# A two-layer graph attention kernel on eight cores: one copy changes its engine, the block norms change their form on GpSimd, and layer 1's opening and closing are reordered

## The chip, the cores and the metric

The kernel runs on the eight cores of one Trainium2 chip. Each core computes one graph of the batch of eight, with no traffic between cores. The metric is the device time of the slowest core in microseconds (us), over several executions. Engines are named as in the profile: PE is TensorE, DVE is VectorE, ACT is ScalarE, POOL is GpSimd, SP is SyncE (here it only starts DMAs). Each engine runs its own instructions strictly in order, and waits on semaphores that other engines raise. All values are float32, except for masks in bfloat16; a float32 matmul shows as two records in the trace.

## The reference

Layer 0 is four-head attention over 1024 nodes of 128 features, with scores clipped to ±10 and absent edges at -10, an output projection, a residual, a norm with gamma and beta, a second residual and a second norm. Layer 1 is four-head attention with a masked softmax, a projection, a residual and a norm.

```python
def L0(x, adj):                                   # per graph: x (1024, 128), adj (1024, 1024)
    q, k, v = x @ Wq.T + bq, x @ Wk.T + bk, x @ Wv.T + bv        # 4 heads of 32
    s = clip(einsum(q, k) / sqrt(32), -10, 10); s = where(adj == 0, -10, s)
    out = (softmax(s) @ v) @ Wo.T + bo + x
    return (out - mean(out)) * rsqrt(var(out) + 1e-5) * gamma + beta
def L1(x, adj):
    s = where(adj == 0, -inf, einsum(q, k) / sqrt(32))
    return (nan_to_num(softmax(s)) @ v) @ wo.T + bo
x = layernorm(x + L0(x, adj))
x = layernorm(x + L1(x, adj))
```

## The kernel before

**Layer 0** goes through 16 steps `s`. The queries are in four blocks of 4, 2, 1 and 1 tiles of 128 (`BLOCKS`; "part" 0 to 3); a step has one block's queries and 512 columns' worth of (key tile, query) pairs per head. For a step, PE makes scores (`score0`, L433), DVE clips and masks them in two units of two heads (`clip`, L722), ACT takes the exponential (`exp0`, L972), PE sums over the keys with ones (`sums`, L449) and multiplies with the values (`mix0`, L468), ACT turns the sum into its inverse by a logarithm and an exponential (`log_sums`, `inverse_sums`, L978 and L982), DVE multiplies (`scale`, L731) and POOL adds the steps of a block (`add`, L1129). PE runs one step ahead with its scores: in iteration `s` it makes `score0(s + 1)`, `mix0(s - 1)` and `sums(s)`.

The small projections fit between, in an order written by hand: `FILLS` gives for each its name, its PSUM bank and the engine that copies it out. `K0.1` is keys 4 to 7 (`project_keys0`, L340), which steps from 4 on need; `mix0(0)` waits for its copy, since both are in bank 7.

A block that is done goes through its first norm (`O0.x`, residual, statistics on DVE at L744 and L750, `deviation` on ACT at L1033 and L1035, `affine`) and its second (`second_stats`, `normalise0`) into `x_tok`. For parts 0 and 1 POOL makes `affine` (L1139 to L1145: one tensor_scalar per tile, then the multiplication by gamma and the addition of x + beta, each over the whole block) and `normalise0` (L1152); DVE makes those of parts 2 and 3. DVE waits for POOL in `second_stats(part)`, which stands in its own order between step 13 and step 14 for part 0.

**The transition** follows. PE turns `x_tok` by a matmul with the identity (`turn_x1`, T1.0 to T1.3, L380), ACT copies it to `x1_t`, PE projects keys and queries (K1.x, Q1.x, L371) and values (V1.x, L367). `half_scores` (L484) are the first tile's queries with keys 0 to 3 and need only T1.0, K1.0 and Q1.0. `other_half_scores` (L492) need all keys. DVE masks them and takes the maximum (`half_mask_max` L796, `other_half_mask_max` L803).

**Layer 1** has 32 units (tile, head) in pairs `p`. For a pair PE makes scores (`score1`, L509), turns the probabilities of the pair before (`turn`, L527), and mixes an older one (`mix1`, L547, in two parts per query tile); DVE masks (`mask_max`, L813), ACT takes the exponential (L1010), and DVE and ACT copy what was turned (L825, L1020). `SLOTS` is the order in which results go through three PSUM banks; one waits for the copy of the third before it. Tiles are finished in `GROUPS` (0,2), (2,4), (4,6), (6,7), (7,8): POOL spreads the inverse sums, PE turns them (`turn_inverse`, R0 to R4, L563), DVE multiplies the mix by them (`norm_context`, L842), PE projects (`project_out1`, O0 to O4, L571), DVE adds the residual (L849), then statistics, deviation and `normalise1` (L862), and SP stores.

Of the kernel before, what the change touches and what calls it, by code (L numbers as in the profile page):

```python
# [91 lines left out]
def turn_slots():  # L92
# [11 lines left out]
    for p in range(3, PAIRS):  # L104
# [34 lines left out]
def build(nc):  # L139
# [16 lines left out]
    with ExitStack() as ctx:  # L156
# [130 lines left out]
        NORM_ORDER = [0, 1, 2, 4, 6, 3, 5, 7] + [2 * PARTS + g for g in range(len(GROUPS))]  # L287
# [40 lines left out]
        def _(pe):  # L328
# [45 lines left out]
            def turn_x1(part):  # L374
# [3 lines left out]
                for t in range(t0, t1):  # L378
                    pe.wait_ge(x1_made[part], t - t0 + 1)
# [17 lines left out]
            def project_last_out0(part):  # L397
# [188 lines left out]
            for s in range(STEPS):  # L586
# [44 lines left out]
            project1("Q1.0")  # L631
            fill("T1.1")
# [4 lines left out]
            half_scores()  # L637
# [4 lines left out]
            fill("Q1.1")  # L642
            project1("Q1.1")
# [4 lines left out]
            project1("K1.2")  # L648
# [614 lines left out]
```

## Time and profile before

| | |
|---|---|
| median of 3 runs | 168.97 us (168.55 to 171.72) |
| profiled execution | 169.53 us, span of its slowest core 167.7 us |
| spans of the eight cores | 164.1 to 167.7 us |
| busy, slowest core (core 5) | PE 147.4, DVE 128.6, ACT 118.7, POOL 51.4 us |

The span is from a core's first to its last instruction. The profile page is of core 5. Its 40 slices are 4.19 us each; a digit is the busy share in tenths:

```profile
PE   7857899999999747993878989999999999999890
...
DVE  1359697999999948667154899977989798979743
ACT  3266898899987947666132877888969986998522
POOL 7600035664553894995700000010002100210020
PEclk9999999999999995699555799999999999999997
```

PEclk is the TensorE clock that was granted, in tenths of the full one. Layer 0 fills slices 0 to 16, the transition 17 to 22, layer 1 the rest.

### The profile page before, as it was taken

How to read it: one execution, taken by the hardware profiler on the slowest of the kernel's cores; microseconds unless marked ns; L12 is line 12 of the kernel's file. 1: busy time of each engine (PE TensorE's matmuls, PEld its weight loads, DVE VectorE, ACT ScalarE, POOL GpSimd, SP SyncE). 2: the span in 40 equal slices, each digit the busy share in tenths (PEclk: the TensorE clock that was granted, in tenths of full speed). 3: DMA queues.
4: the chain of work that ended last, by engine and by line, in shares of the span. 5: the costliest groups of instructions: out<-in, count | busy, mean ns of one | idle time of the engine just before them, and what ended most of it. 6: DMA issues, size and time to landing. Idle time of an engine off the chain costs nothing. (4 is left out here: it accounts for less than half of the span.)

```text
span 167.7 us, 4190 instructions; the slowest of 8 cores (164.1 to 167.7 us)
## 1 busy us (share of the span) xinstructions
PE 147.4 (88%) x1660; PEld 84.8 (51%) x1660; DVE 128.6 (77%) x247; ACT 118.7 (71%) x209; POOL 51.4 (31%) x64
## 2 busy tenths in 40 slices
PE   7857899999999747993878989999999999999890
PEld 2431232233356326572332776767767677676660
DVE  1359697999999948667154899977989798979743
ACT  3266898899987947666132877888969986998522
POOL 7600035664553894995700000010002100210020
PEclk9999999999999995699555799999999999999997
DMA  4999980999300000000001000020000100010002
GB/s 138 235 148 127 255 149 0 150 140 157 62 4 0 4 0 4 0 2 8 8 7 44 2 0 4 0 63 4 2 4 0 35 0 4 2 35 0 0 4 62
DMA packets 8323, 7.80 MB, mean 47 GB/s; under 512 B 2416, under 2 KB 6512, under 8 KB 8304
## 3 DMA queue, kind: packets, MB, share of 16 engines
q0 software_dynamic: 4976, 3.93, 18.4%
q1 hardware_dynamic: 3328, 3.61, 7.7%
q8 instruction: 13, 0.21, 0.6%
q14 instruction: 6, 0.05, 0.1%
HBM read 10.42 MB, written 0.52 MB: 65 GB/s over the span
## 5 line engine op out<-in xcount | busy, mean ns | idle before, releaser
L722 DVE SCALAR_TENSOR_TENSOR stage<-psum,clip_mask 128x1024 f32<-128x1024 f32 x32 | 37.8, 1216 | 4.0 <-issue 2.0
L972 ACT ACTIVATE ring<-stage 128x1024 f32<-128x1024 f32 x32 | 33.7, 1053 | 10.1 <-DVE stage L722 10.1
L1010 ACT ACTIVATE stage<-stage,row_max 128x1024 f32<-128x1024 f32 x32 | 36.5, 1149 | 3.6 <-DVE row_max L803 3.0
L813 DVE CUSTOM_DVE_ANT_0 stage<-psum,bias_mask 128x1024 f32<-128x1024 f32 x28 | 33.2, 1221 | 5.4 <-issue 4.4
L527 PEld LDWEIGHTS psum<-ident,stage 128*128 128x128 f32 x256 | 28.2, 143 | 12.4 <-ACT stage L1010 9.1
L527 PE MATMUL psum<-ident,stage 128*128 128x128 f32 x256 | 32.9, 282 | 0.0
L1020 ACT ACTIVATE ring<-psum 128x512 f32<-128x512 f32 x34 | 18.4, 596 | 10.8 <-PE psum L527 10.8
L433 PE MATMUL psum<-q,k 32*128 32x128 f32 (+2 forms) x256 | 19.3, 420 | 4.9 <-DVE stage L722 4.6
L1129 POOL TENSOR_TENSOR context_sum<-context_sum,scaled 128x512 f32<-128x512 f32 x11 | 14.1, 1283 | 29.3 <-DVE scaled L731 29.1
L1166 POOL TENSOR_TENSOR spread_inv<-inv_sum,ones 128x256 f32<-128x256 f32 (+1 forms) x5 | 2.6, 527 | 65.0 <-DVE inv_sum L832 65.0
L825 DVE COPY ring<-psum 128x512 f32<-128x512 f32 x30 | 19.6, 685 | 1.7 <-PE psum L527 1.7
L468 PE MATMUL psum<-ring,v_tok 128*32 128x128 f32 (+2 forms) x256 | 18.0, 403 | 2.4 <-DVE scaled L731 1.5
L433 PEld LDWEIGHTS psum<-q,k 32*128 32x128 f32 x256 | 10.2, 202 | 18.3 <-DVE stage L722 16.5
L449 PE MATMUL psum<-ring,ones 128*32 128x512 f32 x128 | 17.7, 625 | 1.2 <-ACT v_tok L966 0.8
L547 PE MATMUL psum<-ring,v_tok 128*32 128x128 f32 x512 | 17.3, 276 | 0.0
L509 PE MATMUL psum<-k,q 32*128 32x512 f32 x56 | 16.7, 675 | 0.3 <-DMA q_moved<-q 0.2
L509 PE MATMUL psum<-k,q_moved 32*128 32x512 f32 x56 | 16.7, 675 | 0.0
L547 PEld LDWEIGHTS psum<-ring,v_tok 128*32 128x32 f32 x512 | 13.0, 109 | 3.0 <-ACT ring L1020 1.8
L978 ACT ACTIVATE inverse<-psum 128x512 f32<-128x512 f32 x16 | 9.4, 587 | 4.2 <-PE psum L449 4.1
L468 PEld LDWEIGHTS psum<-ring,v_tok 128*32 128x32 f32 x256 | 6.7, 116 | 9.1 <-DVE scaled L731 4.1
L731 DVE TENSOR_TENSOR scaled<-psum,inverse 128x512 f32<-128x512 f32 x13 | 8.9, 683 | 1.6 <-PE psum L468 1.6
L982 ACT ACTIVATE inverse<-inverse 128x512 f32<-128x512 f32 x16 | 9.9, 620 | 0.0
(104 smaller groups left out, 164.6 us busy)
## 6 DMA issues: line engine op xcount, KB each, us to landing
bias_mask<-adj POOLq DMA_DIRECT2D x1, 2048.0 KB, 16.9
clip_mask<-adj_t POOLq DMA_DIRECT2D x5, 256.0 KB, 12.9
c_in<-pack_c SPq DMA_DIRECT2D x1, 640.0 KB, 8.1
adj_int<-adj_t SPq DMA_DIRECT2D x1, 512.0 KB, 5.9
clip_mask<-adj_t POOLq DMA_DIRECT2D x1, 512.0 KB, 14.0
x_tok<-x SPq DMA_DIRECT2D x1, 512.0 KB, 11.4
b_in<-pack_b SPq DMA_DIRECT2D x1, 448.0 KB, 8.0
a_in<-pack_a SPq DMA_DIRECT2D x1, 386.5 KB, 3.0
```

The costliest lines, as they stand in the source:

```text
L433: mm = pe.matmul(pair_banks(2 * s + h // 2)[:, h % 2, at:at + width(s)], k0[rows, kt * P:(kt + 1) * P], q0[rows, queries(s)], start=True, ...
L449: mm = pe.matmul(bank(sum_bank(s))[HD * h:HD * (h + 1), :], ones[:, :], ring[:, 2 * (s % RING) + h // 2, h % 2 * HALF:(h % 2 + 1) * HALF], ...
L468: mm = pe.matmul(bank(mix_bank(s))[HD * h:HD * (h + 1), at:at + width(s)], v_tok[0][:, kt, HD * h:HD * (h + 1)], ring[:, 2 * (s % RING) + ...
L509: mm = pe.matmul(bank(2 * i + moved), q1[moved][rows, cols], k1[rows, moved * HALF:(moved + 1) * HALF], start=True, stop=True)
L527: mm = pe.transpose(slot_bank(f"T{u}.{c}")[:, t * P:(t + 1) * P], stage[:, u % STAGE, (4 * c + t) * P:(4 * c + t + 1) * P], ident[:, :])
L547: mm = pe.matmul(target[HD * h:HD * (h + 1), qt % 4 * P:(qt % 4 + 1) * P], v_tok[1][:, kt, HD * h:HD * (h + 1)], ring[:, (HEADS * qt + h) ...
L722: dve.scalar_tensor_tensor(out=stage[:, u % STAGE, :].rearrange("p (h n) -> p h n", h=2), in0=pair_banks(u), scalar=0.5, in1=mask_of(s)[:, ...
L813: dve.tensor_tensor_reduce(out=stage[:, u % STAGE, :], in0=psum[:, 2 * (u % 2):2 * (u % 2) + 2, :].rearrange("p b n -> p (b n)"), in1=bias ...
L825: dve.tensor_copy(ring[:, u % TURNED, c * HALF:(c + 1) * HALF], slot_bank(name)).then_inc(copied["dve"], 1)
L972: act.activation(ring[:, u % (2 * RING), :], stage[:, u % STAGE, :], ACT.Exp, scale=EXP_SCALE0).then_inc(l0_exped, 1)
L1010: act.activation(stage[:, u % STAGE, :], stage[:, u % STAGE, :], ACT.Exp, bias=row_max[:, u:u + 1], scale=-1.0, accum_out=row_sum[:, u:u + ...
L1020: act.activation(ring[:, u % TURNED, c * HALF:(c + 1) * HALF], slot_bank(name), ACT.Copy).then_inc(copied["act"], 1)
```

## The change

- `K0.1` is copied out by DVE, after the clips of step 1 (new `take_keys0` on DVE), instead of by ACT; PE projects it in iteration 0, right behind `V0.0`.
- POOL's `affine` subtracts the mean with one tensor_tensor over the block (the mean spread along the features), multiplies by gamma, and only then waits for the deviation, multiplies by it and adds x + beta. `normalise0` likewise has two passes. `deviation(1)` stands ahead of `log_sums` on ACT.
- One `fold` of POOL (L1156, 128 columns) is gone; `O0.3` makes one more matmul.
- On PE, `mix0(15)` and `O0.2` come ahead of T1.0, `half_scores` and `Q1.1` ahead of T1.1 and T1.2, `V1.0` ahead of `other_half_scores`. On DVE and ACT the small work of the norms is in another order, the copy of `V1.0` comes before `other_half_mask_max`, and the bias masks of tiles 2 and 3 are made between the last two `scale`.
- At the end, both halves of tile 6's mix come ahead of R3 and the last turnings, the last group's residual is added by PE (a matmul with the identity into the same bank), and its statistics and its last pass read PSUM. DVE's order follows.

```diff
 FILLS = (
-    [("K0.first", 6, "act"), ("Q0.0", 7, "dve"), ("K0.rest", 4, "act"), ("V0.0", 6, "act"), ("K0.1", 7, "act"),
+    [("K0.first", 6, "act"), ("Q0.0", 7, "dve"), ("K0.rest", 4, "act"), ("V0.0", 6, "act"), ("K0.1", 7, "dve"),
...
 def turn_slots():
...
-            if p == 2 * end + 1:
+            if p == 2 * end + 1 and g < 3:
                 slots.append((f"R{g}", "act"))
...
+    slots.append(("R3", "act"))
     turns(UNITS - 2)
     turns(UNITS - 1)
-    return slots + [("R4", "act"), ("O3", "dve"), ("O4", "dve")]
+    return slots + [("O3", "dve"), ("R4", "act"), ("O4", "dve")]
...
                 if name == "V1.0":
+                    pe.wait_ge(half_masked, 1)
+                if name == "V1.1":
                     pe.wait_ge(l1_masked, 2)
...
-                    pe.wait_ge(l0_folded, 5)
-                    pe.matmul(target, scaled[:, (STEPS - 2) % SCALED, 0:P], w_t["O0"], start=False, stop=False)
+                    pe.wait_ge(l0_folded, 4)
+                    for k in range(2):
+                        pe.matmul(target, scaled[:, (STEPS - 2) % SCALED, k * P:(k + 1) * P], w_t["O0"], start=False, stop=False)
...
+                last = GROUPS[g][1] == T
+                if last:
+
+                    pe.wait_ge(x1_biased, 2)
+                    pe.matmul(slot_bank(name)[:, 0:P], ident[:, :], x_bo[:, T - 1, :], start=True, stop=False)
                 pe.wait_ge(l1_normed, g + 1)
...
+            def take_keys0(name, k_tiles):
+                dve.wait_ge(filled, filled_by(name))
+                dve.tensor_scalar(k0[:, k_tiles[0] * P:k_tiles[1] * P], bank_of(name)[:, 0:(k_tiles[1] - k_tiles[0]) * P],
+                                  b_col["K0"], None, ALU.add).then_inc(taken["dve"], 1)
...
             def affine(part):
                 n, (t0, t1) = 2 * part, tiles(part)
+                at, done = y[:, t0:t1, :], pool_affined[part]
                 pool.wait_ge(moments_made, moments_by(n))
+                pool.tensor_tensor(at, at, spread_tokens(moments[:, n, 0:t1 - t0, 0], t1 - t0), ALU.subtract).then_inc(done, 1)
+                pool.wait_ge(done, 1)
+                pool.tensor_tensor(at, at, spread(row_of(GAMMA), t1 - t0), ALU.mult).then_inc(done, 1)
                 pool.wait_ge(rstd_made, moments_by(n))
-                for t in range(t0, t1):
-                    last = pool.tensor_scalar(y[:, t, :], y[:, t, :], moments[:, n, t - t0, 0:1], rstd[:, n, t - t0:t - t0 + 1],
-                                              ALU.subtract, ALU.mult)
...
+                pool.wait_ge(done, 2)
+                pool.tensor_tensor(at, at, spread_tokens(rstd[:, n, 0:t1 - t0], t1 - t0), ALU.mult).then_inc(done, 1)
+                pool.wait_ge(done, 3)
+                pool.tensor_tensor(at, at, x_beta[:, t0:t1, :], ALU.add).then_inc(done, 1)
```

Three places in the instruction orders carry most of what is moved. The first is DVE in steps 0 to 3 of layer 0; `k` is the key tile k0, `stage` the clipped scores. Before:

```order
L722 SCALAR_TENSOR_TENSOR stage<-psum,clip_mask 128x1024 x2
L707 TENSOR_SCALAR clip_mask<-clip_mask 128x1024
L722 SCALAR_TENSOR_TENSOR stage<-psum,clip_mask 128x1024 x4
L707 TENSOR_SCALAR clip_mask<-clip_mask 128x1024
L731 TENSOR_TENSOR context_sum<-psum,inverse 128x512
```

The same place now:

```order
L738 SCALAR_TENSOR_TENSOR stage<-psum,clip_mask 128x1024 x2
L723 TENSOR_SCALAR clip_mask<-clip_mask 128x1024
L738 SCALAR_TENSOR_TENSOR stage<-psum,clip_mask 128x1024 x2
L701 TENSOR_SCALAR k<-psum,a_in 128x512
L738 SCALAR_TENSOR_TENSOR stage<-psum,clip_mask 128x1024 x2
L723 TENSOR_SCALAR clip_mask<-clip_mask 128x1024
L747 TENSOR_TENSOR context_sum<-psum,inverse 128x512
```

The copy of keys 4 to 7 (L701) has come in between the clips of step 1 and those of step 2. The second place is PE from O0.3's last matmuls to the first `score1`. Before:

```order
L411 MATMUL psum<-b_in,scaled 128x128 x4
L371 MATMUL psum<-x_t,c_in 128x512
L371 MATMUL psum<-x_t,c_in 128x128
L380 MATMUL psum<-ident,x_tok 128x128 x3
L484 MATMUL psum<-k,q 128x512 x4
L371 MATMUL psum<-x_t,c_in 128x384 x2
L380 MATMUL psum<-ident,x_tok 128x128
L371 MATMUL psum<-x_t,c_in 128x128
L492 MATMUL psum<-k,q_moved 128x512 x4
```

The same place now:

```order
L415 MATMUL psum<-b_in,scaled 128x128 x4
L374 MATMUL psum<-x_t,c_in 128x512
L374 MATMUL psum<-x_t,c_in 128x128
L488 MATMUL psum<-k,q 128x512 x4
L374 MATMUL psum<-x_t,c_in 128x384
L383 MATMUL psum<-ident,x_tok 128x128 x3
L374 MATMUL psum<-x_t,c_in 128x384
L383 MATMUL psum<-ident,x_tok 128x128
L374 MATMUL psum<-x_t,c_in 128x128
L370 MATMUL psum<-c_in,x_t 128x128 x4
L496 MATMUL psum<-k,q_moved 128x512 x4
```

The half scores (L488) no longer stand behind the three turnings of `x_tok` (L383), and the four matmuls of V1.0 (L370) have come in ahead of the other half scores. The third place is PE at the very end, from O2 on. Before:

```order
L571 MATMUL psum<-c_in,normed 128x128 x2
L563 MATMUL psum<-ident,spread_inv 128x128
L547 MATMUL psum<-ring,v_tok 32x128 x16
L527 MATMUL psum<-ident,stage 128x128 x16
L547 MATMUL psum<-ring,v_tok 32x128 x16
L563 MATMUL psum<-ident,spread_inv 128x128
L547 MATMUL psum<-ring,v_tok 32x128 x16
L571 MATMUL psum<-c_in,normed 128x128
L547 MATMUL psum<-ring,v_tok 32x128 x16
L571 MATMUL psum<-c_in,normed 128x128
```

The same place now:

```order
L581 MATMUL psum<-c_in,normed 128x128 x2
L552 MATMUL psum<-ring,v_tok 32x128 x32
L568 MATMUL psum<-ident,spread_inv 128x128
L532 MATMUL psum<-ident,stage 128x128 x16
L581 MATMUL psum<-c_in,normed 128x128
L568 MATMUL psum<-ident,spread_inv 128x128
L552 MATMUL psum<-ring,v_tok 32x128 x32
L578 MATMUL psum<-x_bo,ident 128x128
L581 MATMUL psum<-c_in,normed 128x128
```

Tile 6's two mixes stand right behind O2, R3 and the turnings behind them, O3 is projected ahead of tile 7's mixes, and the last projection starts with a matmul of the residual (L578).

## Rows read from the trace of the kernel before

**Rows 1.** The cores view: span and mean granted clock of two cores.

```profile
core 5: 167.7 us, clock 0.933
...
core 7: 164.3 us, clock 0.973
```

**Rows 2.** A stretch of core 5: engines' busy us (instructions), then granted clock (PEclk), DMA.

```profile
89.00:94.00 5.00, 4.78 (x23) 1.99 (x16) 3.07 (x9) 2.82 (x5) 0.00 (x0) 0.50 0.01 3
```

**Rows 3.** Timeline, core 5, first steps: start, us, engine, line, operation, [idle before <-releaser].

```profile
15.36 2.36 DVE L722 SCALAR_TENSOR_TENSOR stage<-psum,clip_mask 128x1024 f32<-128x1024 f32 x2 [0.17 <-PE psum L433]
...
16.48 0.68 ACT L960 ACTIVATE k<-psum,a_in 128x512 f32<-128x512 f32 x1
...
17.21 1.06 PE L468 MATMUL psum<-ring,v_tok 128*32 128x512 f32 x8 [0.90 <-ACT k L960]
...
17.63 0.42 DVE L707 TENSOR_SCALAR clip_mask<-clip_mask 128x1024 bf16<-128x1024 bf16 x1
...
20.30 2.36 DVE L722 SCALAR_TENSOR_TENSOR stage<-psum,clip_mask 128x1024 f32<-128x1024 f32 x2 [1.26 <-PE psum L433]
...
31.49 0.74 DVE L685 TENSOR_SCALAR q<-psum,a_in 128x512 f32<-128x512 f32 x1
```

**Rows 4.** Timeline, core 5, around step 14 of layer 0, and one GpSimd pass later.

```profile
52.06 0.38 DVE L750 BATCH_NORM_AGGREGATE moments<-stats 128x2 f32<-128x6 f32 x4
...
55.25 3.46 POOL L1139 TENSOR_SCALAR y<-y,moments,rstd 128x128 f32<-128x128 f32 x4 [2.63 <-ACT rstd L1035]
...
60.15 1.27 POOL L1145 TENSOR_TENSOR y<-y,x_beta 128x512 f32<-128x512 f32 x1
...
61.46 0.87 DVE L744 BATCH_NORM_STATS2 stats<-y 128x6 f32<-128x128 f32 x4 [2.37 <-POOL y L1145]
...
63.91 2.09 PE L433 MATMUL psum<-q,k 32*128 32x128 f32 x32 [2.83 <-DVE stage L722]
...
144.74 0.61 POOL L1173 TENSOR_TENSOR y<-y,moments 128x256 f32<-128x256 f32 x1
```

**Rows 5.** Timeline, core 7, from step 14 into layer 1.

```profile
60.83 0.87 DVE L744 BATCH_NORM_STATS2 stats<-y 128x6 f32<-128x128 f32 x4 [2.36 <-POOL y L1145]
...
70.11 0.69 DVE L731 TENSOR_TENSOR scaled<-psum,inverse 128x512 f32<-128x512 f32 x1 [0.25 <-issue]
...
75.33 0.72 DVE L773 SCALAR_TENSOR_TENSOR y<-y,rstd,x_beta 128x128 f32<-128x128 f32 x1
...
76.45 0.36 ACT L999 ACTIVATE q<-psum,a_in 128x128 f32<-128x128 f32 x1
...
78.25 1.61 POOL L1152 TENSOR_SCALAR x_tok<-y,moments,rstd 128x128 f32<-128x128 f32 x2 [1.54 <-ACT rstd L1035]
...
79.23 0.30 PE L380 MATMUL psum<-ident,x_tok 128*128 128x128 f32 x1 [3.29 <-POOL x_tok L1152]
...
80.29 2.09 PE L484 MATMUL psum<-k,q 32*128 32x512 f32 x8
...
87.56 0.75 DVE L803 CUSTOM_DVE_ANT_0 stage<-psum,bias_mask,half_max 128x512 f32<-128x512 f32 x1 [2.49 <-PE psum L492]
...
96.30 0.70 PE L509 MATMUL psum<-k,q 32*128 32x512 f32 x2
```

**Rows 6.** Chain that ended last, core 5, its first instruction: start, us, what.

```profile
103.89 1.14 PE psum L509 x8
```

**Rows 7.** Timeline, core 5, the last 12 us.

```profile
155.76 0.30 PE L563 MATMUL psum<-ident,spread_inv 128*128 128x128 f32 x1 [0.88 <-DVE ring L825]
...
161.73 1.08 PE L547 MATMUL psum<-ring,v_tok 128*32 128x128 f32 x32
...
162.88 0.29 DVE L842 TENSOR_TENSOR normed<-psum,turned_inv 128x128 f32<-128x128 f32 x1 [0.68 <-PE psum L547]
...
163.82 0.29 DVE L849 TENSOR_TENSOR y<-psum,x_bo 128x128 f32<-128x128 f32 x1 [0.23 <-PE psum L571]
...
165.33 0.34 DVE L862 TENSOR_SCALAR y<-y,moments,rstd 128x128 f32<-128x128 f32 x1 [0.43 <-ACT rstd L1035]
```

More of the change, by code:

```diff
@@ L284, in build @@
         out_made = [sem(f"out_made{g}") for g in range(len(GROUPS))]
-        NORM_ORDER = [0, 1, 2, 4, 6, 3, 5, 7] + [2 * PARTS + g for g in range(len(GROUPS))]
+        NORM_ORDER = [0, 1, 2, 4, 5, 3, 6, 7] + [2 * PARTS + g for g in range(len(GROUPS))]
         def norm_tiles(n):
@@ L567, in project_out1 @@
                 name = f"O{g}"
+                slot_free(name)
+                last = GROUPS[g][1] == T
+                if last:
+                    pe.wait_ge(x1_biased, 2)
+                    pe.matmul(slot_bank(name)[:, 0:P], ident[:, :], x_bo[:, T - 1, :], start=True, stop=False)
                 pe.wait_ge(l1_normed, g + 1)
-                slot_free(name)
                 for i in range(GROUPS[g][1] - GROUPS[g][0]):
                     mm = pe.matmul(slot_bank(name)[:, i * P:(i + 1) * P], normed1[:, g % 2, i * P:(i + 1) * P], w_t["O1"],
-                                   start=True, stop=True)
+                                   start=not last, stop=True)
                 mm.then_inc(l1_turned, 1)
@@ L617, in _ @@
                     project_out0(1)
+            mix0(STEPS - 1)
+            fill("O0.2")
+            project_last_out0(2)
             pe.wait_ge(l0_logged, STEPS - 1)
@@ L631, in _ @@
             project1("Q1.0")
+            half_scores()
+            fill("Q1.1")
+            project1("Q1.1")
+            pe.wait_ge(l0_scaled, STEPS - 1)
             fill("T1.1")
@@ L665, in _ @@
                 for g, (_, end) in enumerate(GROUPS):
-                    if p == 2 * end + 1:
+                    if p == 2 * end + 1 and g < 3:
                         turn_inverse(g)
@@ L777, in second_stats @@
                 if part < 2:
-                    dve.wait_ge(pool_affined[part], 3)
+                    dve.wait_ge(pool_affined[part], 4)
                 else:
@@ L895, in _ @@
                     first_stats(1)
+                if s == 16:
+                    make_bias_masks(2, 4)
             last_stats(2)
             off_mean(2)
+            affine(2)
+            second_stats(2)
+            second_stats(1)
             last_stats(3)
-            affine(2)
             off_mean(3)
-            second_stats(1)
-            second_stats(2)
+            normalise0(2)
             affine(3)
             second_stats(3)
-            normalise0(2)
             normalise0(3)
@@ L1042, in _ @@
                 exp0(2 * s)
-                if s == 12:
-                    deviation(0)
+                if s in (12, 14):
+                    deviation(s // 2 - 6)
                 if s:
@@ L1049, in _ @@
                     take_values0(0)
-                if s == 1:
-                    take_keys0("K0.1", (4, 8))
-                if s == 14:
-                    deviation(1)
                 if s:
@@ L1060, in _ @@
             inverse_sums(STEPS - 1)
+            deviation(4)
             take_turned_x1(0)
-            deviation(4)
+            deviation(5)
+            deviation(3)
             deviation(6)
@@ L1065, in _ @@
             take_queries1("Q1.0")
-            deviation(3)
-            deviation(5)
             deviation(7)
+            take_queries1("Q1.1")
             take_turned_x1(1)
@@ L1089, in _ @@
                 for g, (_, end) in enumerate(GROUPS):
-                    if p == 2 * end + 1:
+                    if p == 2 * end + 1 and g < 3:
                         take_inverse(g)
@@ L1093, in _ @@
                         deviation(2 * PARTS + g)
+            take_inverse(3)
+            deviation(2 * PARTS + 2)
             copy_turned(UNITS - 2, 1)
@@ L1096, in _ @@
             take_inverse(4)
-            deviation(2 * PARTS + 2)
             deviation(2 * PARTS + 3)
@@ L1211, in _ @@
             fold(scaled[:, (STEPS - 2) % SCALED, :], 2 * P, 4)
-            fold(scaled[:, (STEPS - 2) % SCALED, :], P, 5)
             affine(1)
             normalise0(1)
-            pool.wait_ge(x1_made[0], 4)
+            pool.wait_ge(x1_made[0], 1)
             bias_x1(0, 4)
             for part in range(1, PARTS):
-                pool.wait_ge(x1_made[part], BLOCKS[part][1])
+                pool.wait_ge(x1_made[part], 1)
             bias_x1(4, 8)
```

66 lines of the change are left out of this document (30 added, 36 removed), and 8 rows, old and new, of the table FILLS.

## The prediction

> **What bounds the kernel now.** The cores view comes first, since the slowest core is the time: core 5 spans 167.7 us at a mean clock of 0.933, core 7 164.3 us at 0.973 [rows 1]. Same program, so 3.4 us of the profiled time are core 5's own. The stretches say where: its TensorE clock was 0.50, the lower of the two levels (1.2 of 2.4 GHz), in 89 to 94 us, with PE busy 4.78 of 5 us [rows 2], and step 15's scores at 63.91 take 2.09 us [rows 4], near twice the 1.14 that eight such records of `score1` take [rows 6]. So I take the mechanisms from either core, whichever is clean there, and treat the clock apart.
>
> Next the chain of waits, followed back from the end. Its first instruction is a `score1` at 103.89 us [rows 6], and from there to about 154.9 it holds nothing but PE: layer 1's 13 pairs run at PE's pace, and the change touches none of that work. What can move is what lies before 104 us and behind 155 us. There the timelines show stops, four that matter:
> - DVE waits 1.26 us for scores ahead of step 3's clips at 20.30. PE had stood for the copy of K0.1 (0.90 us idle ahead of `mix0(0)` at 17.21), which ACT made only at 16.48 [rows 3].
> - DVE waits 2.37 us in `second_stats(0)` for POOL's affine of block 0, which began at 55.25, when the deviation was there, though the moments were made by 52.44 [rows 4]. PE behind it idles 2.83 us, and then runs step 15's scores at half clock (2.09 us) [rows 4].
> - In the transition PE idles 3.29 us for POOL's `x_tok` of part 1 (78.25 plus 1.61), and only then comes `half_scores`, though its queries were copied at 76.81. It too shows 2.09 us, and the next DVE masks stand 2.49 us for PE [rows 5].
> - At the end R3 waits 0.88 us for a copy, and behind the last mix (161.73, with its tail to 162.85) a serial chain of normed, projection, residual, statistics, deviation and last pass ends at 165.67 [rows 7].
>
> **The change, part by part.** Sums go against the profiled execution: 169.53 us, span 167.7, so 1.83 us lie around it. It stands 0.6 us over the median of 168.97.
>
> *a. K0.1.* On DVE clips of step 1 end when those of step 2 now begin less the 0.17 us wait, at 15.2. The copy adds a tensor_scalar of 128x512 from PSUM; the nearest row is the queries' 0.74 [rows 3]. Then step 2's clips (2.36), a clip mask (0.42) [rows 3] and `scale(0)` (0.69, as in [rows 5]): step 3's clips start at 15.2 + 0.74 + 2.36 + 0.42 + 0.68 = 19.4 in place of 20.30 (the sum is 19.41). K0.1's matmuls (about 1.1 us) lie behind V0.0, where PE waits for exponentials; `mix0(0)` starts at 16.0, ahead of need. Worth 0.9. No DMA holds a later step, so it carries on. Bounds: 0.2 (if PE paces the steps anyway) to 1.0.
>
> *b. Affine of block 0.* In shifted times the moments are there at 51.5 and POOL is free at 51.7. Four passes over 128x512: a pass with a plain operand takes 1.27, and one with the mean spread took 0.61 for 256 columns, so 1.2 for 512 [rows 4]; I take 1.28 each, 5.1 in all, against 3.46 + 1.3 + 1.27 begun 2.8 later. The deviation, at 54.1, is there when pass two ends. y is ready at 56.8; DVE asks at 58.2 (59.09 before). The stop of 2.37 is gone with 1.4 to spare: worth 2.4. Bounds: 0 (a spread pass at twice its row) to 2.4. PE's 2.83 us gap shrinks to about half a microsecond.
>
> *c. Step 14 to `scale(14)`.* 9.28 us on core 7 (60.83 to 70.11) [rows 5]. ACT paces it, and `deviation(1)` only changes place: 0.
>
> *d. `scale(14)` to `half_scores`.* Core 7: 70.80 to 80.29, 9.5 us [rows 5]. Now `half_scores` waits for Q1.0's copy alone and for O0.3, not for POOL. That copy ended 6.0 after `scale(14)`. Into this path come a bias mask (0.7 us) ahead of `scale(15)`, one matmul more in O0.3 (0.2), two deviations; out go one POOL fold (0.5) and T1.0 ahead of `mix0(15)`. Followed this gives 6.6. Beside it POOL starts part 1's affine earlier, as one fold and 3 us of its old backlog are gone, and x_tok of part 1 comes before PE asks. One more price: DVE's L773 took 0.72 beside a POOL pass on core 7 [rows 5], against 0.34 for a pass of that size alone [rows 7]. The two DVE affines now lie beside POOL's block 1, so I add 0.4: 7.0. Worth 2.5. Bounds: 1.0 (POOL's chain decides as before) to 3.5 (the row's 6.0).
>
> The Trainium skill (SBUF — State Buffer, "SBUF: two separate sides") says that a DVE instruction with two SBUF inputs, or in a two-port mode, and a GpSimd one exclude each other for the whole instruction. It speaks against more passes on GpSimd; the 0.72 agrees with it. By that rule the bias mask would also hold up POOL's last fold by its whole 0.7 us, and the sum would be 0.7 less; by the row it is the 0.4 above.
>
> *e. `half_scores` to the first `score1(3)`.* 16.0 us on core 7 (80.29 to 96.30) [rows 5]. Without half clock `half_scores` is 1.14, as in [rows 6], 0.95 less. Behind it now come Q1.1, T1.1 and T1.2 (about 1.5 of PE, before, T1.1 and T1.2 stood ahead), and V1.0 ahead of the other half, where it covers PE's wait for the last key copy but still costs 0.6. From DVE's masks on, V1.0's copy (0.7) is out of the way. -0.95 + 0.85 - 0.7 = -0.8, worth 0.8. Bounds: a loss of 0.5 to a gain of 1.5. The second queries' DMA is asked for when Q1.1 is copied, 4 us ahead of `score1(2)`, so it is hidden; it costs up to 1 us if Q1.1 is late.
>
> *f. The end.* R3's wait of 0.88 is filled by mixes; the residual of the last tile (0.29 and 0.1 of handing over) goes to PE ahead of time, under the wait for `normed` [rows 7]. Reading PSUM in the last pass costs nothing by these rows. Worth 1.2; bounds 0.3 to 1.3. If T31's turning has to wait for DVE's copy of T30, which now stands behind `norm_context(3)`, a few tenths go back.
>
> Sum: 0.9 + 2.4 + 0 + 2.5 + 0.8 + 1.2 = 7.8. Of core 5's 3.4 us, 0.6 were there by step 14 (61.46 against 60.83 [rows 4, 5]); 2.8 came with half clock behind the two PE gaps, one of which is gone and the other cut to about 1.4 us. All of it away gives 169.5 - 7.8 - 2.8 = 158.9; none, 161.7. With eight cores the slowest tends to keep something: I take 159.7.
>
> **The rivals.** *Half clock stays in the transition.* PE is only some 60% busy from the end of O0.3 to `score1(2)`, in pieces with gaps up to 1.4 us. For it: on core 5 the low level outlasted the gap until past 89 us. Against: no long gap is left. Price: core 5's 2.8, and the 0.95 of `half_scores`: 158.9 + 3.7 = 162.6. The skill (TensorE: Matmul & The Clock Gate, "Why this matters for your kernels") advises against idle gaps between bursts of matmuls because the clock drops; by that rule the shorter gaps speak for my forecast.
>
> *GpSimd and VectorE exclude each other throughout.* By the 0.72 row on every DVE pass with two SBUF inputs and on the moved mask, about 0.4 + 0.4 + 0.7 = 1.5 more: 161.2.
>
> *The gains before step 14 come, the reordering gives nothing* (d at its low end, e a loss): 1.5 + 1.3 less: 162.5.
>
> *Slower.* One mechanism: the passes with a spread operand are slow on POOL for 512 columns. A pass of p gives y at 51.7 + 4p, against 60.5 for the old stop in shifted times: b turns into a loss above p = 2.2, and eats the other 5.4 us above p = 3.5. At p = 4 the time is 169.5 - 5.4 + 7.2 = 171.3. Against it stands the 0.61 row.
>
> A change that does nothing is excluded by b: the stop is in every core's trace, and its cause is gone.
>
> **How the numbers follow.** Forecast 0.60 (its own range 158 to 161.5), half clock 0.20, exclusion 0.08, reordering gives nothing 0.08, slower 0.04. The range 157.5 to 163.5 holds the first four but for their tails, about 0.85; its low end is all upper bounds together. About 2% (3.4 us) is what a measurement of this kernel tells from no change: under 165.6 is faster. Faster 0.94, same 0.03, slower 0.03.
>
> **What would show it.** a: step 3's clips start near 19.4 with no wait for PE's scores. b: `second_stats(0)` with no wait, POOL's four passes under 1.3 each; step 15's scores take about 1.2, not 2.09. d: `half_scores` about 7 us after `scale(14)`, 1.14 long, and no PE wait for POOL ahead of T1.1. e: `score1(3)` some 15.2 later, near 90. Then a chain of PE alone from about 94.5, and in f under 3 us from the last mix's end to the last pass. It is wrong if a new wait stands where one was removed: DVE for ACT's deviations among the norms, or PE for V1.0's copy; or if the granted clock is 0.5 again past 70 us.

## The result and the profile after

The changed kernel took 159.91 us in the median of four runs (159.29 to 739.38), the kernel before 168.76; the ratio is 0.948, with an interval of 0.939 to 0.956. That is faster by 5.2%, 0.2 us from the forecast of 159.7. Executions of one kernel come in a faster and a slower state, with a lower granted clock in the slower one; ratios and their intervals are from the faster state, medians from all executions. In the one execution of 739 us PE was busy 99% of the span and its matmuls took several times as long, so the profile shown here is of another execution of the same kernel (e1 below, 161.24 us, span 159.4). The cores view of it, four of eight:

```profile
core 0: 158.8 us, clock 0.977
core 1: 155.1 us, clock 1.000
core 2: 159.4 us, clock 0.963
core 3: 154.9 us, clock 1.000
```

Two cores ran at full clock and spanned 155 us; six lost some of it and came to 156.2 to 159.4. The sum of the prediction for a core without lost clock was 157.1 (158.9 less the 1.83 around the span). So a core without lost clock was some 2 us faster than I had worked out, and the clock took back more than I had allowed. Both errors nearly cancel, so that the time came out within 0.2 us is luck, and the parts have to be looked at one by one.

The first steps on core 1, which answer to [rows 3] (timeline: start, us, engine, line, operation, [idle before <-releaser]):

```profile
14.40 0.74 DVE L701 TENSOR_SCALAR k<-psum,a_in 128x512 f32<-128x512 f32 x1
...
15.10 2.36 DVE L738 SCALAR_TENSOR_TENSOR stage<-psum,clip_mask 128x1024 f32<-128x1024 f32 x2
...
15.20 1.06 PE L472 MATMUL psum<-ring,v_tok 128*32 128x512 f32 x8 [0.20 <-DVE k L701]
...
18.31 2.34 DVE L738 SCALAR_TENSOR_TENSOR stage<-psum,clip_mask 128x1024 f32<-128x1024 f32 x2
```

Step 3's clips (18.31) start 3.2 us behind those of step 2; before it was 4.9 (15.36 to 20.30). PE's wait for the keys is 0.20.

The same core around step 14, for [rows 4]:

```profile
50.69 1.05 POOL L1156 TENSOR_TENSOR y<-y,moments 128x512 f32<-128x512 f32 x1
...
51.81 1.27 POOL L1158 TENSOR_TENSOR y<-y,c_in 128x512 f32<-128x512 f32 x1
...
52.71 0.66 DVE L723 TENSOR_SCALAR clip_mask<-clip_mask 128x1024 bf16<-128x1024 bf16 x1
...
53.25 1.04 POOL L1161 TENSOR_TENSOR y<-y,rstd 128x512 f32<-128x512 f32 x1 [0.17 <-ACT rstd L1056]
...
53.89 0.95 DVE L728 TENSOR_SCALAR bias_mask<-bias_mask 128x2048 bf16<-128x2048 bf16 x1
...
54.37 1.62 POOL L1163 TENSOR_TENSOR y<-y,x_beta 128x512 f32<-128x512 f32 x1
...
57.62 0.86 DVE L760 BATCH_NORM_STATS2 stats<-y 128x6 f32<-128x128 f32 x4
...
60.06 1.17 PE L437 MATMUL psum<-q,k 32*128 32x128 f32 x32 [0.36 <-DVE stage L738]
```

`second_stats(0)` (57.62) has no wait left; GpSimd's y was ready at 55.99. The two passes with a spread operand take 1.05 and 1.04, less than the 1.27 of a plain one. But two of VectorE's mask passes beside GpSimd's are long: the clip mask 0.66 (0.42 in [rows 3]) and the bias mask 0.95. PE now idles 0.36 us ahead of step 15's scores (60.06) where it idled 2.83, and they take 1.17 for 2.09.

The transition on core 1, for [rows 5]:

```profile
66.45 0.69 DVE L747 TENSOR_TENSOR scaled<-psum,inverse 128x512 f32<-128x512 f32 x1 [0.41 <-issue]
...
70.17 0.67 DVE L789 SCALAR_TENSOR_TENSOR y<-y,rstd,x_beta 128x128 f32<-128x128 f32 x1 [0.29 <-ACT rstd L1056]
...
70.69 1.32 PE L374 MATMUL psum<-x_t,c_in 128*128 128x512 f32 x4 [0.21 <-ACT x_t L1008]
...
72.33 0.30 ACT L1054 ACTIVATE rstd<-moments,eps_col 128x2 f32<-128x2 f32 x1 [0.38 <-DVE moments L766]
...
73.19 0.67 ACT L1013 ACTIVATE k<-psum,a_in 128x512 f32<-128x512 f32 x1
...
73.75 0.36 ACT L1020 ACTIVATE q<-psum,a_in 128x128 f32<-128x128 f32 x1
...
74.16 1.14 PE L488 MATMUL psum<-k,q 32*128 32x512 f32 x8 [2.16 <-ACT q L1020]
...
80.32 1.14 PE L496 MATMUL psum<-k,q_moved 32*128 32x512 f32 x8
```

`half_scores` starts 7.02 us after the end of `scale(14)` (67.14 to 74.16), and takes 1.14. PE still idles 2.16 us ahead of it, where I had put 1.4: K1.0 was projected by about 71.8, but ScalarE copies it at 73.19 only, since `deviation(3)` and `deviation(6)` stand ahead in its order and wait for VectorE's moments. What that gap does to core 2, in the timeline and in its stretches (PE busy, PEld, DVE, ACT, POOL busy with counts, then PEclk, DMA):

```profile
76.05 2.09 PE L488 MATMUL psum<-k,q 32*128 32x512 f32 x8 [2.17 <-ACT q L1020]
...
78.07 1.65 PE L374 MATMUL psum<-x_t,c_in 128*128 128x384 f32 x2
```

```profile
70.00:75.00 5.00, 3.67 (x26) 2.83 (x24) 4.07 (x15) 2.37 (x10) 3.61 (x6) 1.00 0.00 2
75.00:80.00 5.00, 3.95 (x13) 1.69 (x13) 3.30 (x10) 1.74 (x6) 3.21 (x3) 0.57 0.08 16
80.00:85.00 5.00, 3.90 (x19) 2.23 (x21) 1.11 (x5) 1.89 (x6) 0.00 (x0) 0.74 0.17 39
85.00:90.00 5.00, 3.75 (x33) 2.14 (x26) 4.58 (x12) 3.37 (x6) 0.00 (x0) 1.00 0.00 2
```

The same passes take 2.09 and 1.65 where core 1 had 1.14 and 0.91, and the clock is 0.57 and 0.74 from 75 to 85 us.

The end on core 1, for [rows 7]:

```profile
143.96 1.95 PE L552 MATMUL psum<-ring,v_tok 128*32 128x128 f32 x64
...
150.47 0.49 PE L578 MATMUL psum<-x_bo,ident 128*128 128x128 f32 x2
150.61 0.29 DVE L858 TENSOR_TENSOR normed<-psum,turned_inv 128x128 f32<-128x128 f32 x1 [1.25 <-PE psum L552]
...
152.66 0.41 DVE L882 TENSOR_SCALAR y<-psum,moments,rstd 128x128 f32<-128x128 f32 x1 [0.67 <-ACT rstd L1056]
```

Tile 6's two mixes run as one (1.95 for 64 records), the residual's matmul lies in the wait for `normed`, and from the last mix's end to the last pass's end it takes 2.5 us (150.55 to 153.07), against 2.8 before.

### The profile page after: what moved, and what is told of

Same layout as the page of the kernel before. It is cut to its first block, busy times and chain, and to the rows that moved or that the text cites. A ratio compares the mean times of both kernels' runs of the same rounds, so it can differ in the third digit from the quotient of the medians.

```text
span 737.6 us, 4195 instructions; the slowest of 8 cores (335.4 to 737.6 us)
## 1 busy us (share of the span) xinstructions
PE 730.2 (99%) x1664; PEld 349.7 (47%) x1664; DVE 134.6 (18%) x247; ACT 122.1 (17%) x208; POOL 48.0 (7%) x59
## 4 chain that ended last, share of the span: by engine, by line
PE 99%; DVE 0%; ACT 0%; issue 0%; DVEq 0%
PE psum L532 23%; PE psum L437 12%; PE psum L472 11%; PE psum L552 11%; PE psum L453 11%; PE psum L514 11%; PE psum L374 2%; PE psum L353 2%; PE psum L347 1%; PE psum L581 1%; PE psum L370 1%; PE psum L341 1%; PE psum L587 1%; PE psum L396 1%; PE psum L488 1%; PE psum L568 1%
## 5 line engine op out<-in xcount | busy, mean ns | idle before, releaser
L532 PE MATMUL psum<-ident,stage 128*128 128x128 f32 x256 | 171.2, 1033 | 0.0
L532 PEld LDWEIGHTS psum<-ident,stage 128*128 128x128 f32 x256 | 123.1, 504 | 93.4 <-issue 88.7
L437 PE MATMUL psum<-q,k 32*128 32x128 f32 (+2 forms) x256 | 92.6, 1730 | 1.4 <-DVE stage L738 1.4
L453 PE MATMUL psum<-ring,ones 128*32 128x512 f32 x128 | 93.0, 2975 | 0.0
L472 PE MATMUL psum<-ring,v_tok 128*32 128x128 f32 (+2 forms) x256 | 86.3, 1595 | 0.0
L552 PE MATMUL psum<-ring,v_tok 128*32 128x128 f32 x512 | 85.6, 999 | 0.0
L437 PEld LDWEIGHTS psum<-q,k 32*128 32x128 f32 x256 | 42.9, 881 | 85.4 <-issue 79.4
L514 PE MATMUL psum<-k,q 32*128 32x512 f32 x56 | 80.9, 3057 | 0.0
L514 PE MATMUL psum<-k,q_moved 32*128 32x512 f32 x56 | 80.8, 3051 | 0.0
L552 PEld LDWEIGHTS psum<-ring,v_tok 128*32 128x32 f32 x512 | 49.0, 296 | 35.5 <-issue 30.5
L472 PEld LDWEIGHTS psum<-ring,v_tok 128*32 128x32 f32 x256 | 20.0, 247 | 45.5 <-issue 44.3
## 6 DMA issues: line engine op xcount, KB each, us to landing
x_tok<-x SPq DMA_DIRECT2D x1, 512.0 KB, 12.3
```

Of the source, the lines that this page charges most:

```text
L437: mm = pe.matmul(pair_banks(2 * s + h // 2)[:, h % 2, at:at + width(s)], k0[rows, kt * P:(kt + 1) * P], q0[rows, queries(s)], start=True, ...
L453: mm = pe.matmul(bank(sum_bank(s))[HD * h:HD * (h + 1), :], ones[:, :], ring[:, 2 * (s % RING) + h // 2, h % 2 * HALF:(h % 2 + 1) * HALF], ...
L472: mm = pe.matmul(bank(mix_bank(s))[HD * h:HD * (h + 1), at:at + width(s)], v_tok[0][:, kt, HD * h:HD * (h + 1)], ring[:, 2 * (s % RING) + ...
L514: mm = pe.matmul(bank(2 * i + moved), q1[moved][rows, cols], k1[rows, moved * HALF:(moved + 1) * HALF], start=True, stop=True)
L532: mm = pe.transpose(slot_bank(f"T{u}.{c}")[:, t * P:(t + 1) * P], stage[:, u % STAGE, (4 * c + t) * P:(4 * c + t + 1) * P], ident[:, :])
L552: mm = pe.matmul(target[HD * h:HD * (h + 1), qt % 4 * P:(qt % 4 + 1) * P], v_tok[1][:, kt, HD * h:HD * (h + 1)], ring[:, (HEADS * qt + h) ...
```

## The experiments

Each ratio below is against the kernel before, timed beside it on the same chip: e1 to e4 on one chip, e5 to e8 on a second, e9 and e10 on a third. To set the clock apart, each kernel's profile is read core by core at eight marks. The numbers below are us between starts, worked out from the timelines: from step 3's clips to `second_stats(0)`, to `scale(15)`, to `half_scores`, to `other_half_scores`, to `score1(3)`, to the last pair's `score1`, and from there to the end of VectorE's last pass. The first column is the mean over eight cores; of the others one number is what the cores that lost no clock there show, to 0.05 us (lost clock comes on top of it on the rest), and a range is given where no clean value can be told.

| kernel | step 3 clips at | to second_stats(0) | to scale(15) | to half | to other half | to score1(3) | to last score1 | to last pass |
|---|---|---|---|---|---|---|---|---|
| before | 20.02 | 41.15 | 11.0 to 12.6 | 7.1 to 8.7 | 5.7 to 7.0 | 9.95 | 51.45 | 14.47 |
| e2 keys | 18.69 | 41.26 | 11.0 to 12.1 | 7.6 to 8.7 | 6.1 to 6.7 | 9.95 | 51.45 | 14.47 |
| e3 keys, norms | 18.70 | 39.32 | 11.0 | 6.2 | 4.42 | 9.95 | 51.45 | 14.47 |
| e4 no tail | 18.86 | 39.31 | 10.75 | 5.79 | 6.16 | 8.90 | 51.32 | 14.47 |
| e1 changed | 19.00 | 39.32 | 10.76 | 5.79 | 6.16 | 8.90 | 51.20 | 12.67 |
| e7 copies first | 18.72 | 39.32 | 10.76 | 4.85 | 6.16 | 8.90 | 51.19 | 12.67 |

**e1: the changed kernel again.**

> The changed kernel once more, for a profile at the usual clock and a time on the same chip as the three others. By the prediction's sum: 159 to 160.5 us, a span near 157.5; step 3's clips start near 19.4, second_stats(0) has no wait, half_scores is 1.14 us long about 7 us after scale(14), score1(3) near 90, a chain of PE alone from about 94.5. If half clock stays in the transition on the slowest core, that core shows a granted clock of 0.5 for over 5 us between 70 and 90 and the span is nearer to 160.

Measured: 159.52 us, ratio 0.947 (0.940 to 0.954). The places came near those told, with step 3's clips at 19.0 on average and `score1(3)` at 89.0 and 89.2 on the two clean cores. The span is 159.4, which is the branch told for half clock on the slowest core: on six cores the way from `half_scores` to `other_half_scores` was 7.2 to 8.6 in place of 6.16.

**e2: K0.1 alone.** Edit of the kernel before:

```diff
-("K0.1", 7, "act")
+("K0.1", 7, "dve")
...
                     project_values0(0)
-                if s == 1:
                     fill("K0.1")
                     project_keys0("K0.1", (4, 8))
...
+                if s == 1:
+                    take_keys0("K0.1", (4, 8))
                 if s >= 2:
                     scale(s - 2)
```

> The kernel before with one part alone: K0.1 projected in iteration 0 and copied by VectorE behind step 1's clips. Theory (term a): step 3's clips start at 19.4 in place of 20.3 and all behind it shifts by 0.9, so 168.0 for 168.9, a ratio of 0.995. Rival (PE paces the first steps anyway): 0.2 us or less, a ratio over 0.998. A loss would mean that VectorE's 0.74 us copy stands in the path.

Measured: 168.67 us, ratio 0.998 (0.992 to 1.004). By the time alone the rival could stand. The marks say otherwise: step 3's clips are 1.33 us earlier on average (18.69 for 20.02; the earliest core has 18.27 for 19.62), and only 0.1 is given back up to `second_stats(0)` (41.26 for 41.15). In this profile the clock hid it further on: the way from `other_half_scores` to `score1(3)` was 12.3 us on two cores. The question went to e9.

**e3: K0.1 and GpSimd's norms, nothing reordered.** To e2 it adds, on GpSimd, the passes shown in the change, with the waits that go with them (the last `fold` and `deviation(1)` stay):

```diff
-                for t in range(t0, t1):
-                    last = pool.tensor_scalar(y[:, t, :], y[:, t, :], moments[:, n, t - t0, 0:1], rstd[:, n, t - t0:t - t0 + 1],
-                                              ALU.subtract, ALU.mult)
+                pool.tensor_tensor(at, at, spread_tokens(moments[:, n, 0:t1 - t0, 0], t1 - t0), ALU.subtract).then_inc(done, 1)
```

> The kernel before with the copy of K0.1 by VectorE and GpSimd's norms in whole-block passes, nothing reordered. Theory (terms a and b, 3.3 us, and the half clock behind the removed stop, about 1 us on the slowest core): 164.7 to 165.6. Rival (spread passes on GpSimd are slow): second_stats(0) still waits and the time is over 167. Rival (the transition gives it back: GpSimd's chain for x_tok of part 1 still decides): the stop is gone but PE idles longer ahead of T1.1, and the time is 166 to 167.

Measured: 164.57 us, ratio 0.977 (0.969 to 0.985), 3.9 us of 168.9 below before and 3.6 below e2. The interval allows less than 2% as well as more. The stop is gone: 39.32 for 41.26, that is 1.94, not 2.37. And `half_scores` comes 6.2 to 6.6 after `scale(15)` for 7.1 to 8.7 without any reordering, since x_tok of part 1 comes earlier. Core 2 of this run kept its clock up to the other half:

```profile
66.28 0.69 DVE L735 TENSOR_TENSOR scaled<-psum,inverse 128x512 f32<-128x512 f32 x1 [0.73 <-issue]
...
74.20 0.52 PE L380 MATMUL psum<-ident,x_tok 128*128 128x128 f32 x3 [2.75 <-POOL x_tok L1158]
...
74.64 1.14 PE L484 MATMUL psum<-k,q 32*128 32x512 f32 x8
...
79.06 1.14 PE L492 MATMUL psum<-k,q_moved 32*128 32x512 f32 x8 [0.46 <-ACT k L998]
```

From `scale(14)`'s end to `half_scores` it takes 7.67 us, of which 2.75 are PE's wait. (The other half's 4.42 behind it is this core's, too.) Against 9.49 before, 1.8 of the 2.5 us that I gave to the reordering are the norms' doing.

The whole way from `second_stats(0)` to `half_scores` shows it without the clock. It is 19.4 to 19.7 us on all eight cores of the kernel before and of e2, though in each of them seven cores lost clock around step 15 and one did not: PE waits for GpSimd's x_tok at its end ([rows 5]), which hides what happens on PE. In e3 it is 17.2 to 17.6, in the changed kernel 16.5 on every core. And PE's gap ahead of step 15's scores fell from 2.83 to 0.36 us in e3, where no core lost clock any more in the 10 us behind `second_stats(0)`.

**e4: the changed kernel with the old end** (its slots, its order on PE, DVE and ACT, and the residual on VectorE):

```diff
-            mix1(T - 2, 1)
-            turn_inverse(3)
             turn(UNITS - 2)
             turn(UNITS - 1)
-            project_out1(3)
+            mix1(T - 2, 1)
             turn_inverse(4)
             mix1(T - 1, 0)
+            project_out1(3)
             mix1(T - 1, 1)
             project_out1(4)
```

> The changed kernel with the end as it was before: R3 and both turnings ahead of tile 6's second mix, the last residual on VectorE, statistics and last pass from SBUF. Theory (term f): 1.2 us slower than the changed kernel on this chip, 1.5 us from the last mix's end to the last pass's end longer by 0.4, and R3's wait of 0.9 back. Rival (the end is bound elsewhere, by the stores): within 0.3 us of the changed kernel.

Measured: 162.04 us, ratio 0.961 (0.954 to 0.968), against 0.947 for e1: 2.3 us of 168.9 apart, with intervals that just touch. The marks give 1.8 for the end (14.47 to 12.67), where 1.2 was expected, and 0.1 ahead of it. Four of the eight cores have 7.4 to 8.6 from `half_scores` to `other_half_scores`, behind the same 2.16 us gap. From the start of `normed` to the end of the last pass it is 2.46 us in e1 (150.61 to 153.07) and 2.79 before [rows 7], so 0.3 are the residual; the other 1.5 come from the order, with R3's wait of 0.88 in it. What the rest of the 1.5 is made of was not taken apart.

**e5: the gap filled.** The changed kernel with matmuls of zeros where PE waits for Q1.0:

```diff
             project1("Q1.0")
+            for _ in range(8):
+                pe.matmul(bank_of("Q1.1"), zeros[:, 0:P], zeros[:, :], start=True, stop=True)
             half_scores()
```

> The changed kernel with eight matmuls of zeros (128x512, bf16) put in front of half_scores, where TensorE idles 2.16 us for the copy of Q1.0; they write a bank that nobody reads before it is overwritten and delay nothing. Theory (half clock is set off by that gap): the granted clock is 1.00 from 70 us on in every core, half_scores to other_half_scores takes the 6.2 us of the two clean cores in all eight, where it took 7.2 to 8.6 in six of them, and the slowest core is nearer the fastest: 157 to 158 us. Rival (the thin work behind it sets it off): six cores still show 7.2 or more and the time stays within 0.5 us of the changed kernel.

Measured: 157.51 us, ratio 0.935 (0.930 to 0.939). In all eight cores the way is 6.15 or 6.16, and the spans are 154.5 to 155.7. The filled gap on core 7:

```profile
71.76 1.89 PE L642 MATMUL psum<-zeros 128*128 128x512 bf16 x8
...
74.08 1.14 PE L488 MATMUL psum<-k,q 32*128 32x512 f32 x8 [0.43 <-ACT q L1022]
```

`half_scores` is at the same place as before in its chain (5.78 after `scale(15)`), so the 2.0 us that this gains on the changed kernel (0.935 against 0.947 of 168.9) are clock. e8, the changed kernel but for one mask and timed on the same chip as e5, took 159.64, which is 2.1 more. The rival, that the thin work behind the gap sets off the half clock, fell: that work is the same here. That the gap does it is shown for this place.

**e6: e3 with its gap filled** (ten such matmuls ahead of T1.1).

> K0.1 on VectorE and GpSimd's whole-block norms, nothing reordered, as in e3, with ten such matmuls of zeros in front of T1.1, where TensorE idles 2.77 us for x_tok. Theory (the reordering of the transition is worth nothing by itself but takes the long gap away, so its 2.5 us are the clock's): all cores behave as e3's one clean core, 31.6 us from second_stats(0) to score1(3), and the time is that of e4 at full clock, 159.3 to 160.5. Rival (the reordering shortens the path itself): 161.5 or more at full clock.

Measured: 161.82 us, ratio 0.959 (0.953 to 0.964). By the time this is the rival's line. By the marks it is neither: all cores have 6.2 and 4.41, but on six of eight the way to `score1(3)` is 10.3 to 11.7 in place of 9.95, and five of these six have a clock of 0.66 to 0.73 in 80 to 85 us. So half clock comes here too, later and without the filled gap; what sets it off there was not tested. At full clock the two orders are alike: from `second_stats(0)` to `score1(3)` two clean cores of e6 have 31.55 us, the changed kernel's clean ones 31.60. So the reordering shortens nothing at full clock. Yet e4, which is e3 with the reordering up to layer 1, is 2.7 us faster than e3 (0.961 for 0.977). Since the way is the same at full clock and 31.9 to 36.5 us on e3's cores against 31.6 to 34.0 on e4's, what it is worth is clock that isn't lost.

**e7: ScalarE's copies first.** The changed kernel with

```diff
-            deviation(3)
-            deviation(6)
             take_keys1("K1.0")
             take_queries1("Q1.0")
+            deviation(3)
+            deviation(6)
             deviation(7)
```

> The changed kernel with ScalarE's copies of K1.0 and Q1.0 ahead of deviation(3) and deviation(6), behind which they wait 1.2 us. Theory: half_scores starts 1.2 us earlier, TensorE's gap ahead of it falls from 2.2 to 1.0 us, other_half_scores comes about 1 us earlier and half clock is rarer: 157 to 158.3. Rival (x_tok of part 1, delayed by the deviation, or the key chain decides): half_scores is earlier but other_half_scores within 0.3 us of the clean cores' place, and only the clock gains.

Measured: 157.17 us, ratio 0.930 (0.925 to 0.935), the lowest of all, though the interval overlaps e5's. Core 2:

```profile
72.38 0.67 ACT L1013 ACTIVATE k<-psum,a_in 128x512 f32<-128x512 f32 x1
...
72.95 0.36 ACT L1020 ACTIVATE q<-psum,a_in 128x128 f32<-128x128 f32 x1
...
73.26 0.35 DVE L782 SCALAR_TENSOR_TENSOR y<-psum,moments,c_in 128x128 f32<-128x128 f32 x1
...
73.75 1.14 PE L488 MATMUL psum<-k,q 32*128 32x512 f32 x8 [1.23 <-DVE y L782]
```

Measured from `scale(15)`, the copy of K1.0 is 1.3 us earlier than in the changed kernel, but `half_scores` only 0.94 (4.85 for 5.79), where 1.2 was expected. A new wait stands in its place: `half_scores` also needs the PSUM bank of O0.3, which VectorE has read at 73.61 (L782), 0.3 us after Q1.0 was copied. All behind it follows, and with a gap of 1.23 us every core has 6.15 or 6.16: no half clock in the transition on any core. PE never waits for x_tok of part 1, so the rival fell.

**e8: the bias masks back behind `copy_turned(3)`.**

> The changed kernel with the bias masks of tiles 2 and 3 back behind copy_turned(3). In the changed kernel that mask took 0.79 us and GpSimd's fold beside it 1.06 for 0.73. Theory (it is hidden there, and would cost 0.7 in VectorE's chain of layer 1's first pairs): scale(15) to half_scores is 0 to 0.3 us shorter without it, and score1(3) to score1(15) longer by 0.1 to 0.3: within 0.5 us of the changed kernel. Rival (exclusion of the two engines is dear): 0.5 us faster or more.

Measured: 159.64 us, ratio 0.945 (0.938 to 0.952): no difference in time that can be told. GpSimd and VectorE do hold each other up. In the changed kernel (core 1) the mask and the fold beside it, and without the mask there (core 0 of e8) the same fold, and VectorE's affine behind it:

```profile
67.06 0.79 DVE L728 TENSOR_SCALAR bias_mask<-bias_mask 128x2048 bf16<-128x2048 bf16 x1
67.38 1.06 POOL L1176 TENSOR_TENSOR scaled<-scaled 128x256 f32<-128x256 f32 x1
```

```profile
67.02 0.73 POOL L1175 TENSOR_TENSOR scaled<-scaled 128x256 f32<-128x256 f32 x1
...
69.81 0.35 DVE L789 SCALAR_TENSOR_TENSOR y<-y,rstd,x_beta 128x128 f32<-128x128 f32 x1 [0.29 <-ACT rstd L1055]
...
73.49 1.14 PE L488 MATMUL psum<-k,q 32*128 32x512 f32 x8 [1.84 <-ACT q L1019]
```

The fold takes 0.73 for 1.06 and the affine 0.35 for the 0.67 at 70.17 above. Up to the affine both kernels are equal (1.79 us from `scale(15)`), so the affine is what brings `half_scores` 0.32 forward: the late fold had moved a pass of GpSimd's on top of it. Behind the turned copies the masks cost 0.6 (51.78 for 51.20), where 0.1 to 0.3 was expected, so their new place is worth 0.3. PE's gap ahead of `half_scores` is 1.84 us here, and three of the eight cores lost clock behind it (7.7 for 6.16).

**e9: e7 with K0.1 back on ScalarE** (e2's edit undone).

> e7's kernel (ScalarE's copies of K1.0 and Q1.0 first), in which half clock is nearly gone, with K0.1 back on ScalarE and projected in iteration 1. Theory (term a is real, and hidden in e2's time by the clock): step 3's clips start 1.3 us later, near 20.0 on average, and so does the end: 158.2 to 158.8 where e7 took 157.2. Rival (the gain is lost on the way): within 0.3 us of e7.

Measured: 160.21 us, ratio 0.940 (0.931 to 0.949), 1.7 us of 169 behind e7's 0.930, but the intervals overlap, and e7 ran on another chip. The two executions in which every core kept a mean clock of 0.997 or more took 157.95 and 158.12. On six cores of the profile step 3's clips start at 19.7 to 20.4, 20.03 on average for e7's 18.72, and everything behind follows e7's distances to 0.1. On two they start at 22.3 and 23.8. A stretch of core 6 there:

```profile
12.00:16.00 4.00, 3.22 (x17) 0.75 (x16) 1.42 (x2) 2.71 (x4) 0.00 (x0) 0.50 1.19 134
```

The clock is 0.50 in 12 to 16 us; the same stretch of core 1 of e1 has 1.00. So the marks show term a as 1.3 us, and the time does not speak against it but cannot show it alone. Where it comes from is in every core: from step 2's clips to step 3's it is 3.2 us with K0.1 on VectorE (e1, e2, e7) and 4.8 to 4.9 with K0.1 on ScalarE (before; e9, but for the core at 22.3, which has 5.4). Whether K0.1's new place also makes that early half clock rarer stays open: cores 0 and 2 of e1 had step 3's clips past 20 us, at 0.63 and 0.71 in that stretch.

**e10: e7 with four matmuls of zeros ahead of `half_scores`.**

> e7's kernel with four matmuls of zeros in the 1 us gap ahead of half_scores. Theory (no half clock is left to remove): within 0.3 us of e7's 157.2. Rival: another 0.5 us, if e7's slowest core (clock 0.984) is the clock's doing.

Measured: 157.54 us, ratio 0.933 (0.928 to 0.938), no different from e7: nothing is left to remove there. e7's slowest core had lost its clock elsewhere, in the first steps (0.72 in 12 to 16 us).

## Why the time came out as predicted, and which steps did not, point by point

- **The sum** for a core without lost clock was 157.1, and two cores spanned 155. Of these 2 us, 0.6 are what core 5 had lost by step 14, which the sum kept. The others are the terms below against core 7 of the kernel before: a 0.4 more, b 0.5 less, c 0.4 more, e 0.2 more, f 0.6 more, and 0.2 between `score1(3)` and the last `score1`, where I had no term.
- **What bounds it** held: every stop that was named is gone or smaller, and from `score1(3)` on the distance is 51.2 us for 51.45.
- **a**, 0.9: measured 1.3. I let VectorE's 0.74, 2.36, 0.42 and 0.69 follow each other without overlap. The last three take 3.2 us where the sum had 3.5, and the copy costs 0.57 where nothing waits for PE, since each pass starts a little before the one ahead has ended. It carried on, less 0.1.
- **b**, 2.4: measured 1.94. The mechanism was as told, and the spread passes were faster (1.05 for the 1.28 taken). What was missed are VectorE's two mask passes beside them, 0.66 and 0.95 us, where [rows 3] have 0.42 for the first; the second took 0.70 in the kernel before. These 0.5 us are what is lacking. That it is the two engines holding each other up follows from all the passes of this kind on the eight cores of before, e1, e3, e5 and e8: the clip mask takes 0.41 to 0.43 in 208 passes with GpSimd idle and 0.65 to 0.67 in the 32 beside the new norm passes, the bias mask 0.68 to 0.69 in 104 and 0.94 to 0.97 in 32.
- **GpSimd and VectorE beside each other** cost more places than the one to which I gave 0.4 us. On the path it is the 0.5 of b and the affine's 0.3, so 0.8; the rival of full exclusion would have added 1.5 to the 0.4. The Trainium skill's rule (SBUF — State Buffer, "SBUF: two separate sides") has a VectorE pass with two SBUF inputs, or in a two-port mode, and a GpSimd one exclude each other for a whole instruction. The direction agrees; each lengthening was less than what was left of the other's pass when the two met (on core 1 the fold 0.33 with 0.47 of the mask left, the clip mask 0.24 with 0.37, the bias mask 0.27 with 0.40). Which engine pays is not fixed either. On core 1 of the kernel before:

```profile
54.58 3.46 POOL L1139 TENSOR_SCALAR y<-y,moments,rstd 128x128 f32<-128x128 f32 x4 [2.64 <-ACT rstd L1035]
...
54.86 0.70 DVE L712 TENSOR_SCALAR bias_mask<-bias_mask 128x2048 bf16<-128x2048 bf16 x1
```

  There the bias mask takes 0.70, near its 0.68 alone, and the first of the four tensor_scalars beside it takes 1.13 where the other three take 0.78 each.
- **c**, 0: at full clock it is 8.83 us in e3 and in the changed kernel, and 8.84 on the one core of the kernel before that kept its clock there. The 9.28 of core 7 held 0.45 of half clock, which I had not seen; it was hidden in the time, as GpSimd's chain set `half_scores` (under e3).
- **d**, 2.5: measured 2.5 in sum (7.02 us for the 7.0 forecast), but the step was wrong in its reason, and that the sum fits is luck. I gave it to `half_scores` no longer waiting for x_tok; 1.8 of it came with the norms alone (e3), and the other 0.7 is paid back behind `half_scores`.
- **e**, 0.8: measured 15.05 for 16.0, so 0.95, but made up otherwise. At full clock the old order takes 14.36 (two cores of e6), so half clock was 1.65 of the 16.0 and not only the 0.95 of `half_scores`; and the new order behind `half_scores` costs 0.7, where I had put 0.15. That is what d gained by it.
- **f**, 1.2: measured 1.8. The term was mis-sized: R3's wait of 0.88 and the residual's 0.3 make up 1.2, and 0.6 more came with the rest of the order; the wait for VectorE's copy of T30 that I had allowed for did not come. Reading PSUM was not quite free: the last pass took 0.41 for 0.34.
- **The clock** is the step that failed. I put the remaining gap at 1.4 us and what the slowest core keeps at 0.8 us. The gap was 2.16 us, half clock stood behind it on six of eight cores and cost up to 2.4 us. On the slowest, core 2, 1.9 us more went in the first steps (20.17 for core 1's 18.31, clock 0.71 in 12 to 16 us); by step 14 I had counted 0.6 us for a slowest core. I had followed ScalarE's order, but let the moments come in time; `deviation(3)` and `deviation(6)` held up a copy that had nothing to do with them. The rival "half clock stays in the transition", which I gave 0.20, is what happened on six cores. It gave 162.6 because it stood on a sum of 158.9, and that was 2 us too high. By PE's gap ahead of `half_scores`, the cores that lost clock right behind it were six (e1) and four (e4) of eight at 2.16 us, three at 1.84 (e8), and none at 1.23 (e7), 0.43 (e5) and 0.35 (e10). The Trainium skill's advice against idle gaps between bursts of matmuls (TensorE: Matmul & The Clock Gate, "Why this matters for your kernels") agrees in direction with e5 and e7.
- **The other rivals**: that the reordering gives nothing is true at full clock (e6 against e1 and e4), but not of the time, where it saved clock; the slow spread passes fell with 1.05 us. The low end of the range, 157.5, was called all upper bounds together; these give 157.0 (9.7 us in place of 7.8).

## What to carry to other kernels

Where PE waits at a stage's border, look at what stands ahead of the awaited copy in the copying engine's own order: two deviations of a chain that is not urgent held a copy up by 1.3 us and the matmuls behind it by 0.9, and the half clock that the gap set off cost up to 2.4 on a core. Compare variants core by core between marks in the program: e2's 1.3 us were invisible in the median and exact in the marks. And before crediting a reordering with its gain, run the neighbouring edit without it.

## What was not expected of the hardware

- On GpSimd a tensor_tensor whose second operand is spread along the features took 1.04 us for 128x512 floats, against 1.27 to 1.29 with two full operands, and 0.61 against 0.73 for 256 columns.
- Eight idle-time matmuls of zeros, 1.9 us long, kept all eight cores of the profile at full clock through the transition and made the kernel 2.0 us faster (e5).
- Of two passes of GpSimd and VectorE side by side, sometimes both were longer (fold 1.06 for 0.73, mask 0.79 for 0.68) and sometimes GpSimd's alone (1.13 for 0.78, mask 0.70).
- One execution of the changed kernel took 739 us, with PE busy 99% of the span; the next longest of all executions took 185.6 us, and its cause stays open.
